# Normalising two row pairs behind three eviction corrections on VectorE

### What does this kernel compute?

```python
def _layernorm(x, axis=-1, eps=1e-05):
    m = jnp.mean(x, axis=axis, keepdims=True)
    v = jnp.var(x, axis=axis, keepdims=True)
    return (x - m) / jnp.sqrt(v + eps)
...
    x = _layernorm(x + _L0_gnn_ref(x, adj, adj, L0_gnn_bias), axis=-1)      # x + (adj*adj)^T x + bias
    x = _layernorm(x + _L1_gnn_ref(x, adj, L1_gnn_W_lang, ...), axis=-1)
...
# _L1_gnn_ref
    z_l = jnp.einsum('bnd,ed->bne', h, W_lang)
    z_g = jnp.einsum('bnd,ed->bne', h, W_grav)
    v = jnp.einsum('bnd,ed->bne', h, W_V)
    ...                                  # A_l: clipped cosine similarities of z_l, A_g: exp(-distance^2) of z_g
    K = w_l * K_l + (1.0 - w_l) * K_g    # each A masked by adj and divided by its row sums
    out = jnp.einsum('bnm,bmd->bnd', K, v)
    return jnp.einsum('bnd,ed->bne', out, W_O)
```

### What was edited?

On VectorE, in every group that has both a previous and a next one, the two calls that normalise the first two pairs of the next group (`norm_rows(nxt, 0)`, `norm_rows(nxt, 1)`) stand after `p_low` of units 0 to 2 and ahead of `add_bias(nxt, 2)`; they stood ahead of `scale_rows(before)`. No operation, tile or wait is added or removed, and the lists of the other engines are the same.

```diff
@@ -1353,15 +1353,14 @@
                 clamped_sums(before)
                 inverse_sums(before)
                 row_factors(before)
-                if has_next:
-                    norm_rows(nxt, 0)
-                    norm_rows(nxt, 1)
                 scale_rows(before)
                 sum_sides(before)
                 p_low(g, 0)
                 p_low(g, 1)
                 p_low(g, 2)
                 if has_next:
+                    norm_rows(nxt, 0)
+                    norm_rows(nxt, 1)
                     add_bias(nxt, 2)
                 p_low(g, 3)
```

### What did one profiled run look like?

The page is one execution under the profiler, slowest core; times in us unless marked ns, Lnnn a source line. Parts: engine busy times, 40 slices in busy tenths (PEclk is TensorE's granted clock), DMA queues, the critical chain, the costliest instruction groups (busy, mean ns, idle before and its releaser), DMA issues.

```text
span 521.5 us, 15645 instructions
## 1 busy us (share of the span) xinstructions
PE 503.5 (97%) x5858; PEld 268.7 (52%) x5858; DVE 433.2 (83%) x1006; ACT 407.9 (78%) x844; POOL 256.9 (49%) x344
## 2 busy tenths in 40 slices
PE   9899997999989999999999999999999999999993
PEld 7544553645455454646464554546464645546461
DVE  1667779898797989899898989898998989797585
ACT  1569956888879898988988898889889896847546
POOL 0245465555455554546465455556464655534021
PEclk9999999999999999999999999999999999999998
DMA  8996365485755857575766758574756654655304
GB/s 193 314 160 158 106 148 84 125 216 67 241 106 166 201 164 188 138 199 95 227 124 193 159 171 198 164 191 130 200 104 217 134 182 93 173 124 136 119 3 161
DMA packets 99884, 81.77 MB, mean 157 GB/s; under 512 B 72976, under 2 KB 77328, under 8 KB 97936
## 3 DMA queue, kind: packets, MB, share of 16 engines
q1 hardware_dynamic: 99856, 81.39, 62.6%
HBM read 21.27 MB, written 16.78 MB: 73 GB/s over the span
## 4 chain that ended last, share of the span: by engine, by line
PE 79%; DVE 7%; DMA 5%; ACT 3%; issue 2%; SPq 2%; POOL 1%; DVEq 0%; POOLq 0%; ACTq 0%
PE proj L573 20%; PE proj L526 15%; PE ps_t L595 7%; PE ps_k L573 7%; PE proj L538 6%; PE ps_k L526 5%; PE ps_k L538 4%; PE front L477 4%; DMA o<-in_L_gnn_W_O 2%; PE proj L796 2%; DMA x_in<-in_x 2%; PE front L675 2%; PE ps_t L538 2%; PE ps_t L675 1%; DMA h<-y 1%
## 5 line engine op out<-in xcount | busy, mean ns | idle before, releaser
L1528 POOL TENSOR_TENSOR x_lo<-x_in,x_hi 128x512 f16<-128x512 f32 x60 | 71.2, 1188 | 48.4 <-ACT x_hi L825 48.3
L1533 POOL TENSOR_TENSOR h_lo<-y,h_hi 128x512 f16<-128x512 f32 x60 | 70.4, 1193 | 40.5 <-ACT h_hi L829 40.5
L573 PE MATMUL proj<-m_hi,ht_hi 128*64 128x512 f16 x384 | 73.9, 379 | 0.0
L573 PE MATMUL proj<-m_hi,ht_lo 128*64 128x512 f16 x384 | 73.8, 379 | 0.0
L573 PE MATMUL proj<-m_lo,ht_hi 128*64 128x512 f16 x384 | 73.8, 379 | 0.0
L538 PE MATMUL proj<-ht_turn,l_turn 64*64 64x512 f16 x432 | 69.0, 380 | 0.0
L835 ACT ACTIVATE p_hi<-proj 128x512 f16<-128x512 f32 x96 | 51.5, 594 | 17.9 <-PE proj L538 17.9
L1121 DVE TENSOR_TENSOR p_lo<-proj,p_hi 128x512 f16<-128x512 f32 x96 | 60.1, 682 | 2.4 <-ACT p_hi L835 2.4
L888 ACT ACTIVATE o<-o,nmr,rstd 128x512 f32<-128x512 f32 x60 | 43.9, 803 | 2.3 <-POOL nmr L1554 1.7
L1074 DVE SCALAR_TENSOR_TENSOR y<-front,xinv,bias_b 128x512 f32<-128x512 f32 x60 | 43.3, 742 | 2.5 <-DMA h<-y 2.4
L595 PE MATMUL ps_t<-p_hi,ht_hi 128*64 128x128 f16 x512 | 43.9, 219 | 0.6 <-DVE p_lo L1121 0.3
(11 more groups left out here) (278 smaller groups left out, 1603.5 us busy)
## 6 DMA issues: line engine op xcount, KB each, us to landing
x_in<-in_x SPq DMA_DIRECT2D x32, 512.0 KB, 7.9
h<-y SPq DMA_DIRECT2D x15, 1024.0 KB, 5.4
out<-o SPq DMA_DIRECT2D x15, 1024.0 KB, 5.2
ht_turn<-ht_hi SPq DMA_DIRECT2D x16, 192.0 KB, 5.0
ht_turn<-ht_lo SPq DMA_DIRECT2D x16, 192.0 KB, 3.3
ht_turn<-ht_hi SPq DMA_DIRECT2D x16, 128.0 KB, 5.0
ht_turn<-ht_lo SPq DMA_DIRECT2D x16, 128.0 KB, 4.2
w_raw_lang<-in_L_gnn_W_lang SPq DMA_DIRECT2D x4, 256.0 KB, 3.5
```

Source lines behind the costliest of these rows:

```text
L573: mm = pe.matmul(value_bank[p][q * N:(q + 1) * N, :], a[g.parity][:, k, rows:rows + N], b[:, k, :], start=(n == 0), stop=(n == len(passes) ...
L1528: pool.tensor_tensor(x_lo[:, p, :], x_in[g.parity][:, p, :], x_hi[:, p, :], ALU.subtract).then_inc(xlo_ready, 1)
L1533: pool.tensor_tensor(h_lo[:, MIXED[n], :], rows[:, MIXED[n], :], h_hi[:, MIXED[n], :], ALU.subtract).then_inc(hlo_ready, 1)
```

### How fast was the old version?

| | before |
|---|---|
| median of 3 runs | 521.02 us (520.72 to 524.1) |
| profiled execution | 523.35 us, its span 521.5 us |
| TensorE (PE) busy | 503.5 us, 97% |
| VectorE (DVE) busy | 433.2 us, 83% |
| ScalarE (ACT) busy | 407.9 us, 78% |
| GpSimd (POOL) busy | 256.9 us, 49% |
| chain that ended last | PE 79%, DVE 7%, DMA 5%, ACT 3% |
| PE idle for `p_lo` ahead of a projection | 4.3 us in 2 waits, the longest 2.7 us |
| mean granted TensorE clock | 0.996 |

### What was expected?

The prediction took TensorE, busy for 97% of the span, to set the pace. It added 1.4 us of loss at the kt_lo gate to 521.0 us, giving 522.4 us, with a range of 520.3 to 532 us.

### Faster or slower?

Run time went up by 0.82%.

| | before | changed |
|---|---|---|
| median of 10 runs | 522.5 us (520.09 to 524.1) | 525.92 us (525.32 to 528.97) |
| profiled execution | 523.35 us, span 521.5 us | 525.56 us, span 523.7 us |
| ratio to before | | 1.0082, 95% interval 1.0053 to 1.0111 |

The changed kernel is slower by 0.8%: the two medians lie 3.4 us apart, and the ratio of 1.0082 stands for 4.3 us. The page of the changed kernel: busy time by engine, and the chain that ended last by engine.

A forecast was written before the change was run, and what follows sets the result against it.

The forecast's parts named there:

- No gain from the earlier `p_lo`: VectorE's p_lo of units 0 to 2 come about 0.8 us earlier, but TensorE then waits at kt_lo: no gain.
- The loss of 0.11 us per group behind `cfac`: On VectorE, c_sb must await cfac's result, so the list behind slips 0.11 us, paid at kt_lo in up to 14 groups.
- The later `h_hi` and `h_lo` cost nothing: Delayed h_hi and h_lo of the first pairs have room before their transposes are needed; no time was added.
- The collision with `x_lo`: Second normalisation meets GpSimd's other x_lo; if held 1.16 us, kt_lo slips in 14 groups, to about 538 us.
- the sum of 1.4 us: Total loss forecast at the kt_lo gate: a slip of 0.11 us in up to 14 groups.

### Why was the prediction right, and what it mis-sized?

The main cause of the slower time: behind the three `p_lo` (the subtractions that free PSUM banks for TensorE) the second normalisation falls on the moment at which GpSimd starts its 1.16 us subtraction `x_lo` for pair 1. In groups 5, 7, 9, 11 and 13 (counted by VectorE's small product `cfac`, one to a group) VectorE is the one held: its instruction lasts 1.47 us instead of 0.54, and TensorE waits 0.95 to 1.16 us for the `kt_lo` that comes behind it. With `x_lo` of that pair cut to 8 columns, and the change otherwise in place, the time fell from 525.92 us to 521.29 us, and the distance of two groups from 58.69 us to 57.78 us, against 57.52 us in the kernel before.

- **No gain from the earlier `p_lo`: right.** It was said that `p_lo` of units 0 to 2 comes earlier, that nothing in a settled group waits for it, and that TensorE only moves its wait to the gate of `kt_lo` (the products that are held until `kt_lo` is there), which has the same VectorE work ahead of it. In the first looped group the wait for `p_lo` shrank from 2.73 to 1.10 us, and a wait of 0.80 us ahead of the gate joined it: 1.90 us together, and the kernel before with only `x_lo` of pair 1 cut waited 1.89 us there, all of it for `p_lo`. So no time was won there by the earlier `p_lo`, as far as single executions can tell. With the second normalisation alone moved, `p_lo` was 0.45 us earlier and two settled groups took 57.53 us against 57.52.
- **The loss of 0.11 us per group behind `cfac`: right, and small.** The product `c_sb` needs `cfac`, and the first normalisation, which does not, used to start while `cfac` was ending. Without the collision `c_sb` starts 0.87 us behind `cfac`'s start, where the normalisation started at 0.75 us, and `kt_lo` starts 0.13 us later behind `cfac` than before the change. Two groups took 0.26 us more. With the first normalisation left in its place this was gone. The loss shows in the settled groups of the profiles; it is too small for the medians.
- **The later `h_hi` and `h_lo` cost nothing: right.** With the second normalisation alone moved, two groups took 57.53 us, as before. For the first pair, the changed kernel without the collision leaves no room for such a cost beside the 0.13 us, and ScalarE's `kt_hi` came in time: VectorE's waits for it are 2.7 us in total in both kernels.
- **The collision with `x_lo`: the step that was mis-sized.** It was named as the way to 538 us and left out of the sum of 522.4 us. The second normalisation was reckoned to start at 261.60 us and `x_lo` at 261.65 us, from the rows of one group, and the collision was put at either none or 14 holds of 1.16 us. What happened lies between, in the number of holds and in the size of one: in ten settled groups five holds of 0.92 us (1.91 - 0.99) and five in which GpSimd was held instead, at no cost, besides two holds of 0.84 and 0.73 us in groups 2 and 3. Odd and even groups differ by 0.06 us: the second normalisation started 0.08 us ahead of `x_lo` in group 8 (288.62 + 0.46 against 289.16) and won, and 0.02 us ahead of it in group 7 (259.30 against 259.32) and lost. In both groups `x_lo` starts 4.21 us behind the start of `cfac`; the 0.06 us are in `cfac`, which takes 0.83 us in group 7 and 0.77 us in group 8. They could be read before the change, one group further on than the rows that the forecast used:

```profile
286.23 0.77 DVE L1197 TENSOR_TENSOR cfac<-dinv,rk 128x8 f32<-128x8 f32 x1
```

  So the sum of 1.4 us lacked five holds, 5 x 0.92 = 4.6 us. With ten times 0.13 us they make 5.9 us, and from `cfac` of group 4 to the end the profiles show 5.8 us. Whether the two holds in groups 2 and 3 cost time is not shown: from `cfac` of group 1 to that of group 4 the changed kernel took 88.7 us, and without any hold it took 89.2 us. Over whole runs the change cost 2.8 to 5.8 us (the 95% interval of the ratio).

The time of 525.9 us lies inside the range of 520.3 to 532 us and under 1% from before, as was held likeliest; the likeliest value of 522.4 us was 3.5 us too low. In differences, 1.4 us was forecast and some 4.3 us measured (0.82% of 522.5); this one term, 4.6 us, is larger than the 2.9 us that are missing. That the measured time fell inside the range is in part luck: nothing in the forecast gave a value between no hold and a hold in every group.

### What carries over to other kernels?

When VectorE work is moved within its list, look at what GpSimd does at the new place, not only at who waits for the result: the normalisation, SBUF to SBUF, was held for most of what was left of `x_lo`, while `p_lo`, which reads PSUM, took 0.67 to 0.68 us either way. Not every operation on SBUF is held: the row statistics (`stats<-y`) took 0.68 us inside `h_lo`, as elsewhere. VectorE and GpSimd in group 7 of the kernel before:

```profile
263.87 0.68 DVE L1093 BATCH_NORM_STATS2 stats<-y 128x6 f32<-128x512 f32 x1
```

```profile
262.76 2.28 POOL L1533 TENSOR_TENSOR h_lo<-y,h_hi 128x512 f16<-128x512 f32 x2
```

Where the two starts come out less than 0.1 us apart, a shift of 0.06 us decided who was held here. Such a collision has to be priced for odd and even groups separately, since it may come in part of the groups rather than in none or all. And an earlier result helps only if the next gate moves too: here every `p_lo` came earlier and the wait went to `kt_lo`, behind the same amount of VectorE work.

### What did the runs show of the hardware?

- The order of two rows' starts did not tell who is held once they were 0.02 us apart: the normalisation's row began at 259.30 us, `x_lo`'s at 259.32 us, and the normalisation was the one held, as in all five odd groups from 5 to 13, where the starts lie 0.01 to 0.02 us apart. At 0.08 us apart the earlier row won in all five even groups, as it did at 0.14 and 0.20 us with the second normalisation alone moved.
- A held instruction seems to be released before the row of the holder ends. This is an estimate: it takes it that a held instruction, once released, needs its usual time. The held normalisation ended at 259.30 + 1.47 = 260.77 us; with its own 0.54 us it ran from 260.23 us, while `x_lo`'s row ends at 260.48 us. In the kernel with both normalisations one operation later the pair ended at 265.40 us, so ran from 264.41 us with its 0.99 us, and `x_lo`'s row ended at 264.66 us. Both times the release comes 0.25 us ahead of the row's end, 0.91 and 0.90 us after its start. In group 3 of the changed kernel, where the pair started 0.16 us behind `x_lo`, the same working gives 0.90 us again (141.63 + 1.73 - 0.99 - 141.47).
- A hold on GpSimd's side is as real, and here free: with the second normalisation alone moved, VectorE was first in every settled group, `x_lo` took 1.34 to 1.42 us, and two groups took 57.53 us, as before.
